# Two stages of a convolution-attention-expert kernel: a reordered landmark pipeline and unequal expert chunks

## The chip, the cores and the metric

The kernel runs on one NeuronCore of a Trainium2 chip. The metric is device microseconds from the first to the last instruction of one launch, the median of several runs. The engines go by the names of the profile: PE (TensorE), PEld (its weight loads), DVE (VectorE), ACT (ScalarE), POOL (GpSimd), SP (the queue that issues most transfers).

## The reference

The input is 32 images of 16 x 16 positions and 128 channels in float32: 8192 rows, 64 row tiles of 128. Three residual layers follow each other: window attention after a group norm, Nystrom (landmark) attention after a layer norm, and a mixture of experts after a layer norm. The change touches the second and the third.

```python
# landmark attention, per image (256 rows) and per head (8 heads of 16)
q_l = q.reshape(b, HEADS, M, l, DIM_HEAD).mean(3)     # 64 landmarks, averages of 4 rows
k_l = k.reshape(b, HEADS, M, l, DIM_HEAD).mean(3)
attn1 = softmax(q @ k_l.T); attn2 = softmax(q_l @ k_l.T); attn3 = softmax(q_l @ k.T)
out = attn1 @ moore_penrose_iter_pinv(attn2) @ (attn3 @ v) + conv33(v)
# experts: 8 of them, each row goes to its best two
topk_vals, topk_idx = top_k(x @ Wg + bg, 2)
out = sum over the two of softmax(topk_vals) * ((silu(a) * g) @ W2 + b2),  a, g = split(x @ W1 + b1)
```

## The kernel before

The stages run one after the other, each in a block of its own with a barrier behind it: window attention, norm statistics, landmarks, value convolution, pseudo-inverse, attend, norm statistics, experts. Within a stage every engine has its own program, written out in full; engines meet at semaphores only.

**Landmarks.** A loop of ticks handles one image per tick, with later steps of earlier images mixed in. For image n DVE normalises two row tiles (`norm`, L796); PE transposes them (`transpose_h`, L711); ACT copies them out with the layer norm's scale and shift (`copy_h`, L902); DVE sums each four columns and scales by a quarter (`mean_h`, L832 and L834); PE projects keys and landmark queries (`project_k`, L736 and L737), queries (`project_q`, L741) and values (`project_v`, L758). The scores of all heads against 256 keys and 64 landmark keys are four matmuls j of 32 rows each (two heads to a matmul), into four PSUM banks (`sims`, L703), issued as two groups of two. DVE takes the maxima (`maxima`, L817 and L818), ACT exponentiates and sums rows (`exp`, L928 and L929). PE transposes the 256-key part (`transpose_p3`, L719), multiplies it with the values (`values`, L749; the output is transposed), transposes the result back (`transpose_y`, L765), and DVE scales it by the reciprocal sums. POOL normalises the 64-key part (L953) and prepares the residual (L959 to L963).

**Experts.** The 64 row tiles are cut into 4 chunks of 16. A chunk is routed: ACT normalises rows (L1594), PE transposes them (L1516) and computes logits (L1525), DVE finds each row's two experts and a slot in a list sorted by expert (L1662 to L1740; the last gives the indices). POOL scatters the rows to that list in DRAM, two indirect transfers per row tile (L1817). The list is padded to tiles of 256 slots, 2 x 16 x 128 / 256 + 7 = 23 per chunk, 92 in all. A loop of steps handles one such tile per step: load, transpose (L1538), up (L1546, L1550), ACT's silu, DVE's product (L1763), down (L1558), DVE's bias and copy (`finish_y`, L1770), store. Chunk 0 is routed ahead of the loop, each other chunk in the steps of the chunk before it. When a chunk's tiles are stored, POOL gathers its rows back, two indirect transfers per row tile into 6 buffers (L1825), and DVE adds them to the residual (`put_together`, L1781) at fixed steps, two row tiles at a time; SP writes the output. POOL's program is: scatter 0, 1, 2, gather 0, scatter 3, gather 1, 2, 3.

Of the kernel before, what the change touches and what calls it, by code (L numbers as in the profile page):

```python
# [7 lines left out]
F32 = mybir.dt.float32  # L8
# [4 lines left out]
P = 128  # L13
IMGS = 32
TOK = 256
TILES = IMGS * TOK // P

# [600 lines left out]
def landmarks(nc, a, keep):  # L618

    LKEYS = TOK + LM  # L620
    with ExitStack() as ctx:
# [8 lines left out]
        v_all, a_all, y_all, kl_all, q_dram = (keep[k] for k in ("v", "attn2", "y", "kl", "q_dram"))  # L630
        w = sb("w", [P, 3 * P])
# [4 lines left out]
        hsum = sb("hsum", [P, LM])  # L636
# [4 lines left out]
        sums = [sb(f"sums{i}", [P, 2 * LP]) for i in range(2)]  # L641
        rs = [sb(f"rs{i}", [P, 2 * LP]) for i in range(2)]
# [3 lines left out]
        rsum, rmax, cmax = sb("rsum", [P, LP]), sb("rmax", [P, LP]), sb("cmax", [P, LP])  # L646
        yT = sb("yT", [P, P])
        cr, crr = sb("cr", [P, 2]), sb("crr", [P, 2])

        ht_ps = ps("ht", [P, 512])  # L650
        qk_ps = ps("qk", [P, 512])
        v_ps = ps("v", [P, 512])
        pt_ps = ps("pt", [P, 2, 2, P])
        sim_ps = ps("sim", [P, LP, 512])
        block = ctx.enter_context(nc.Block())

        TICKS = range(IMGS + 3)
# [10 lines left out]
        def vals(n):  # L668
            return v_all[:, n * TOK:(n + 1) * TOK].rearrange("p (c d) -> p c d", c=2)

        @block.sync
        def _(sp):
# [5 lines left out]
            sp.dma_start(halves[:, :], a["halves"]).then_inc(s["c_loaded"], 16)  # L678

# [11 lines left out]

        CONSTS = 16 * 6

        @block.tensor
        def _(pe):
            def sims(n, g):
                if g == 0:
                    pe.wait_ge(s["qlx_done"], n + 1)
                    pe.wait_ge(s["k_done"], n + 1)
                at_least(pe, s["pair_done"], LP * (n - 1) + 2 * g + 2)  # L700
                for j in range(2 * g, 2 * g + 2):
# [5 lines left out]
            def transpose_h(n):  # L707
                pe.wait_ge(s["hn_ready"], n + 1)
                at_least(pe, s["q_done"], n)
# [1216 lines left out]
```

## Time and profile before

| what | value |
|---|---|
| median of 3 runs | 1590.43 us (1587.4 to 1591.35) |
| the profiled execution's own time | 1590.64 us |
| its span, first to last instruction | 1588.9 us |
| PE / DVE / ACT / POOL busy | 80% / 61% / 53% / 44% of the span |
| mean granted clock of TensorE | 0.895 |
| landmark stage | 411.3 to 643.6 us of the span |
| expert stage | 1106.9 to 1588.9 us of the span |

Busy shares are averages over eight stages with different limits, so each stage is read by itself. Times in rows are microseconds from the span's start unless they say ns. A bracket at the end of a row says how long the engine sat idle before it and which engine's instruction ended that.

### The profile page before, as it was taken

What the parts mean: (1) busy time and instruction counts of PE and PEld (TensorE: products, weight loads), DVE (VectorE), ACT (ScalarE), POOL (GpSimd) and SP (SyncE); (2) the same over time, 40 slices, a digit from 0 to 9 for tenths busy, and PEclk for the clock granted to TensorE, in tenths of its full rate; (3) what the DMA queues carried; (4) which work ended last, traced back from release to release, by engine and by line L of the source; (5) the groups of instructions that cost most, each with busy time, mean ns of one, the idle gap of its engine ahead of it and who ended that gap; (6) DMA issues with size and microseconds to landing.
All of it is one profiled execution on the core that took longest, in us unless ns stands there. A gap on an engine that the chain in (4) does not pass through costs nothing. (4 is left out here: it accounts for less than half of the span.)

```text
span 1588.9 us, 44297 instructions
## 1 busy us (share of the span) xinstructions
PE 1272.0 (80%) x16894; PEld 1022.9 (64%) x16894; DVE 970.5 (61%) x2461; ACT 839.3 (53%) x2146; POOL 696.8 (44%) x792
## 2 busy tenths in 40 slices
PE   5888988899589998879999997996229856959960
PEld 2566656666366665469889896885218855859860
DVE  2566666767488887147787787996306516535542
ACT  1455556556477887245545553565126743636640
POOL 2344344434243443027456472321340775773635
PEclk9999999999699999889899897998559987979985
DMA  3000000000100000083000001111312333534532
GB/s 43 26 25 21 26 25 26 22 26 9 56 21 22 21 21 22 0 223 86 4 3 4 3 4 33 35 39 28 99 53 68 103 100 100 151 108 137 148 92 66
DMA packets 144445, 83.40 MB, mean 52 GB/s; under 512 B 39104, under 2 KB 139008, under 8 KB 144256
## 3 DMA queue, kind: packets, MB, share of 16 engines
q1 hardware_dynamic: 127616, 59.75, 13.6%
q0 software_dynamic: 8192, 16.79, 3.7%
q10 hardware_dynamic: 8448, 4.20, 0.9%
q8 instruction: 136, 2.23, 0.6%
q14 instruction: 53, 0.43, 0.1%
HBM read 35.60 MB, written 40.89 MB: 48 GB/s over the span
## 5 line engine op out<-in xcount | busy, mean ns | idle before, releaser
L1168 POOL TENSOR_TENSOR pi_base<-pi_wy,pi_lin 128x320 f32<-128x320 f32 x192 | 159.4, 871 | 156.2 <-ACT pi_lin L1133 156.2
L524 POOL TENSOR_TENSOR wa_sc<-wa_sc,wa_mx 128x1024 f32<-128x1024 f32 x64 | 121.8, 1902 | 206.1 <-DVE wa_mx L339 206.1
L1817 POOL DMA_INDIRECT x_sorted<-moe_vn,moe_idx x128 | 124.7, 974 | 129.2 <-DVE moe_idx L1740 91.1
L1763 DVE SCALAR_TENSOR_TENSOR moe_act<-moe_g,moe_ws,moe_sil 128x256 f32<-128x256 f32 x184 | 80.4, 479 | 162.4 <-ACT moe_sil L1613 156.9
L1825 POOL DMA_INDIRECT moe_gb<-y_sorted,moe_idx x128 | 122.6, 958 | 104.5 <-DMA y_sorted<-moe_yo 48.5
L1558 PE MATMUL moe_y<-moe_ws,moe_act 128*128 128x128 f32 x736 | 100.9, 282 | 53.8 <-DVE moe_yo L1770 53.7
L1558 PEld LDWEIGHTS moe_y<-moe_ws,moe_act 128*128 128x128 f32 x736 | 98.2, 197 | 61.8 <-DVE moe_act L1763 56.8
L1148 DVE SCALAR_TENSOR_TENSOR pi_cub<-pi_ps,pi_wy 128x320 f32<-128x320 f32 x192 | 94.4, 492 | 64.1 <-ACT pi_lin L1133 45.4
L1132 ACT ACTIVATE pi_w<-pi_ps 128x256 f32<-128x256 f32 x192 | 87.0, 453 | 86.6 <-PE pi_ps L1073 86.6
L1607 ACT ACTIVATE moe_xT<-moe_tr 128x256 f32<-128x256 f32 x92 | 35.3, 384 | 157.5 <-PE moe_tr L1538 156.9
L1073 PE MATMUL pi_ps<-pi_wy 64*64 64x80 f32 x3072 | 112.6, 231 | 5.2 <-issue 5.2
L333 DVE TENSOR_TENSOR wa_sc<-wa_s,wa_bm 128x512 f32<-128x512 f32 x128 | 82.2, 684 | 53.5 <-PE wa_s L216 53.5
L1073 PEld LDWEIGHTS pi_ps<-pi_wy 64*64 64x64 f32 x3072 | 109.7, 134 | 5.8 <-issue 5.8
L1079 PE MATMUL pi_ps<-pi_cub,pi_w 64*64 64x80 f32 x3072 | 111.0, 229 | 2.5 <-issue 2.5
L1079 PEld LDWEIGHTS pi_ps<-pi_cub,pi_w 64*64 64x64 f32 x3072 | 108.2, 133 | 2.9 <-issue 2.9
L1546 PE MATMUL moe_a<-moe_xT,moe_ws 128*128 128x256 f32 x368 | 100.0, 396 | 0.0
L1133 ACT ACTIVATE pi_lin<-pi_ps 128x320 f32<-128x320 f32 x192 | 99.1, 516 | 0.0
L1550 PE MATMUL moe_g<-moe_xT,moe_ws 128*128 128x256 f32 x368 | 96.8, 386 | 0.0
L238 PEld LDWEIGHTS wa_o<-wa_vx,wa_pT 128*64 128x64 f32 x2048 | 67.5, 138 | 42.4 <-ACT wa_onT L436 30.1
L238 PE MATMUL wa_o<-wa_vx,wa_pT 128*64 128x18 f32 x2048 | 69.8, 210 | 26.9 <-ACT wa_pT L430 26.9
L1781 DVE SCALAR_TENSOR_TENSOR keep_t<-moe_gb,moe_wt,keep_t 128x128 f32<-128x128 f32 x128 | 39.6, 348 | 84.3 <-DMA moe_gb<-y_sorted,moe_idx 84.3
L1623 ACT ACTIVATE moe_ws<-moe_w_all 128x772 f32 x92 | 78.0, 847 | 22.5 <-issue 22.5
(222 smaller groups left out, 3140.2 us busy)
## 6 DMA issues: line engine op xcount, KB each, us to landing
x_sorted<-pi_zeros SPq DMA_DIRECT2D x8, 1472.0 KB
moe_xr<-x_sorted SPq DMA_DIRECT2D x92, 128.0 KB
y_sorted<-moe_yo SPq DMA_DIRECT2D x92, 128.0 KB, 1.8
wa_x_in<-in_x ACTq DMA_DIRECT2D x16, 256.0 KB, 2.8
wa_kx<-wa_kT SPq DMA_DIRECT2D x256, 16.0 KB
q_scratch<-lm_qs SPq DMA_DIRECT2D x32, 128.0 KB
at_qT<-q_scratch SPq DMA_DIRECT2D x32, 128.0 KB, 2.1
out<-keep_t SPq DMA_DIRECT2D x32, 128.0 KB
```

What stands on the lines that cost most here:

```text
L238: m = pe.matmul(o_ps[64 * w:64 * w + 64, c:c + 2 * (HD + 1)], pT[u % 2][:, j, 64 * w:64 * w + 64], vx[k % 2][:, 2 * u + w, j, :, :], start ...
L524: pool.tensor_tensor(sc[u][:, :, :], sc[u][:, :, :], mx[u][:, :].unsqueeze(2).to_broadcast([P, HEADS, E]), ALU.subtract).then_inc(s["sub_d ...
L1073: m = pe.matmul(prod(i, WID)[r, j, :], wy[i][r, j, 0:LM], wy[i][r, j, :], start=True, stop=True)
L1079: m = pe.matmul(prod(i, WID)[r, j, :], w2[i][r, j, :], cub[i][r, j, :], start=True, stop=True)
L1133: act.activation(flat(lin[i]), bank[i][:, 0:LP * WID], ACT.Copy, scale=15.0 / 13.0).then_inc(s[f"lin_done{i}"], 1)
L1148: dve.scalar_tensor_tensor(out=flat(cub[i]), in0=bank[i][:, 0:LP * WID], scalar=-1.0 / 7.0, in1=flat(wy[i]), op0=ALU.mult, op1=ALU.add).th ...
L1168: pool.tensor_tensor(base[i][:, :, :], wy[i][:, :, :], lin[i][:, :, :], ALU.subtract).then_inc(s[f"base_done{i}"], 1)
L1546: m = pe.matmul(a_ps[i % 2][:, f, :], ws[i % WS][:, P * f:P * f + P], xT[i % 2][:, :], start=True, stop=True)
L1550: m = pe.matmul(g_ps[i % 2][:, f, :], ws[i % WS][:, DFF + P * f:DFF + P * f + P], xT[i % 2][:, :], start=True, stop=True)
L1558: m = pe.matmul(y_ps[:, P * b:P * b + P], act_in[i % 2][:, f, P * b:P * b + P], ws[i % WS][:, 2 * DFF + P * f:2 * DFF + P * f + P], start= ...
L1817: pool.indirect_dma_start(out=x_sorted[c][:, :], out_offset=bass.IndirectOffsetOnAxis(ap=idx[:, k, CT * c + T:CT * c + T + 1], axis=0), in ...
L1825: pool.indirect_dma_start(out=gb[n % GB][:, :], out_offset=None, in_=y_sorted[c][:, :], in_offset=bass.IndirectOffsetOnAxis(ap=idx[:, k, C ...
```

## The change

In the landmark stage the order of each engine's program is new. The four score matmuls of an image are one group, and they wait until all exponentials of the image before are done. The projections run two images ahead of the scores. The averages come from PE: a matmul of the normalised rows with a constant `avg` of 128 x 32 beside each transpose. The value product keeps the attention part as the stationary operand and multiplies per head by 17 columns, the values and a column of ones, so that sums and results land untransposed and `transpose_y` goes; the sums of the 256-key exponentials on ACT go. `norm` moves from DVE to POOL, the copy of queries from ACT to DVE. The values are kept with 17 columns per head; convolution and attend read them with that stride.

In the expert stage the chunks have 8, 20, 24 and 12 row tiles (15, 27, 31 and 19 slot tiles, 92 as before). Chunks 0 and 1 are routed ahead of the loop, chunk 2 from step 1 and chunk 3 from step 17. The logits wait for one constant, not for all eight. There are 12 gather buffers, and the steps at which `put_together` runs are 36 to 41, 52 to 66, 80 to 94 and 94. POOL's order of scatters and gathers is the same.

```diff
 TILES = IMGS * TOK // P
+CHUNKS = (8, 20, 24, 12)
...
+        TICKS = range(-3, IMGS + 2)
...
+            def sims(n):
+                pe.wait_ge(s["qlx_done"], n + 1)
+                pe.wait_ge(s["k_done"], n + 1)
+                at_least(pe, s["pair_done"], LP * n)
+                for j in range(LP):
                     r = slice(32 * j, 32 * j + 32)
...
+                at_least(pe, s["hT_done"], n)
+                at_least(pe, s["y_done"], n - 4)
                 for c in range(2):
-                    m = pe.transpose(ht_ps[:, P * c:P * c + P], hn[n % 2][:, c, :], ident[:, :])
+                    pe.transpose(hy_ps[:, P * c:P * c + P], hn[n % 2][:, c, :], ident[:, :])
+                    m = pe.matmul(hy_ps[:, TOK + LM // 2 * c:TOK + LM // 2 * (c + 1)], hn[n % 2][:, c, :], avg[:, :], start=True, stop=True)
                 m.then_inc(s["hT_ready"], 1)
...
             def values(n):
+                pe.wait_ge(s["v_done"], n + 1)
+                pe.wait_ge(s["hT_done"], min(n + 5, IMGS))
+                        for hh in range(2):
+                            r = slice(64 * hh, 64 * hh + 64)
+                            m = pe.matmul(y_out()[r, j, :], p3T[n % 2][:, j // 2, j % 2, c, r], vals(n)[:, c, 2 * j + hh, :],
+                                          start=(c == 0), stop=(c == 1))
+                m.then_inc(s["y_ready"], 1)
...
             for n in TICKS:
                 if live(n):
+                    sims(n)
                 if live(n - 2):
                     transpose_p3(n - 2, 1)
+                if live(n - 1):
+                    column_sums(n - 1)
+                if live(n + 2):
+                    project_k(n + 2)
                 if live(n - 2):
+                    values(n - 2)
+                if live(n + 2):
+                    project_v(n + 2)
+                    project_q(n + 2)
+                if live(n - 1):
+                    transpose_p3(n - 1, 0)
+                if live(n + 3):
+                    transpose_h(n + 3)
...
             for n in TICKS:
+                if live(n - 1):
+                    reciprocals(n - 1)
+                if live(n + 1):
+                    copy_v(n + 1)
+                    spread_ql(n + 1)
                 if live(n):
+                    maxima(n, 0)
                 if live(n + 1):
+                    copy_q(n + 1)
                 if live(n):
                     maxima(n, 1)
+                if live(n - 1):
+                    row_sums(n - 1)
+                    column_max(n - 1)
+                if live(n - 2):
+                    scale_y(n - 2)
...
+                at_least(act, s["q_ready"], n - 1)
+                act.activation(hT[n % 2][:, :], hy_ps[:, 0:LKEYS], ACT.Identity, bias=ln_b[:, 0:1], scale=ln_w[:, 0:1]).then_inc(s["hT_done"], 1)
...
-                    act.activation(p3[b][:, j, :], sim_ps[:, j, 0:TOK], ACT.Exp, bias=nm[b][:, 0, j:j + 1], accum_out=sums[b][:, j:j + 1])
+                    act.activation(p3[b][:, j, :], sim_ps[:, j, 0:TOK], ACT.Exp, bias=nm[b][:, 0, j:j + 1])
                     act.activation(p2[b][:, j, :], sim_ps[:, j, TOK:LKEYS], ACT.Exp, bias=nm[b][:, 1, j:j + 1],
-                                   accum_out=sums[b][:, LP + j:LP + j + 1]).then_inc(s["pair_done"], 1)
+                                   accum_out=sums[b][:, j:j + 1]).then_inc(s["pair_done"], 1)
...
             for n in TICKS:
+                if live(n + 1):
+                    copy_k(n + 1)
                 if live(n - 2):
                     copy_p3(n - 2, 0)
+                if live(n + 2):
+                    copy_h(n + 2)
                 if live(n - 2):
                     copy_p3(n - 2, 1)
+                if live(n):
+                    exp(n, 0)
+                    exp(n, 1)
...
+            def norm(n):
+                at_least(pool, s["hT_ready"], n - 1)
+                for c in range(2):
+                    m = pool.tensor_scalar(hn[n % 2][:, c, :], rows(n, c), mean[:, 2 * n + c:2 * n + c + 1], rr[:, 2 * n + c:2 * n + c + 1],
+                                          ALU.subtract, ALU.mult)
+                m.then_inc(s["hn_ready"], 1)
...
+            norm(0)
             for n in TICKS:
+                if live(n - 1):
+                    normalise(n - 1)
+                if live(n + 1):
+                    keep_kl(n + 1)
+                if live(n + 4):
+                    norm(n + 4)
+                if live(n + 3):
+                    residual_base(n + 3)
...
-    CH, CT = 4, 16
     ST = 256
...
+    CTS, SLOT_TILES = CHUNKS, [ct + EXPERTS - 1 for ct in CHUNKS]
...
-    WS, XR, YO, GB = 3, 4, 3, 6
+    WS, XR, YO, GB = 3, 4, 3, 12
...
+        ROUTED_FROM = {2: 1, 3: 17}
+        PUT_FROM = (BEGIN[2] - 6, BEGIN[2] + 10, BEGIN[3] + 7, STEPS)
...
+        def rows_ahead(i, j):
+            return [(c, i - first - j) for c, first in ROUTED_FROM.items() if 0 <= i - first - j < groups(c)]
+
+        def part_ahead(i, j):
+            return [c for c, first in ROUTED_FROM.items() if i == first + groups(c) + j]
...
+            return [(c, q) for c in range(CH) for q in range(CTS[c] // 2) if i == min(PUT_FROM[c] + (3 * q + 1) // 2, STEPS - 1)]
...
-            for g in range(4):
+            pe.wait_ge(s["wg_loaded"], 16)
+            for g in range(groups(0)):
                 transpose_rows(0, g)
-                if g:
-                    logits(0, g - 1)
-            logits(0, 3)
+            for g in range(groups(0)):
+                logits(0, g)
+            transpose_rows(1, 0)
+            transpose_rows(1, 1)
+            for g in range(groups(1)):
+                logits(1, g)
+                if g + 2 < groups(1):
+                    transpose_rows(1, g + 2)
             counts(0)
+            counts(1)
             for i in range(STEPS):
...
+            for g in range(groups(1)):
+                normalise(1, g)
+                if g >= 1:
+                    copy_rows(1, g - 1)
+            copy_rows(1, groups(1) - 1)
             exp(0)
+            exp(1)
             for i in range(STEPS):
...
+            for c in range(2):
+                compare(c)
+                compare2(c)
+                ties(c)
+                ties2(c)
+                ranks(c)
+                choose(c)
+                place(c)
+                weigh(c)
...
+                for part, j in ((compare, 2), (compare2, 3), (ties, 3), (ties2, 4), (ranks, 4), (choose, 5), (place, 6), (weigh, 7)):
+                    for c in part_ahead(i, j):
...
+        "avg": ((p[:, None] // 4 == np.arange(LM // 2)) * 0.25).astype(np.float32),
```

## Rows read from the trace of the kernel before

**Rows 1.** Windows: length; busy PE, PEld, DVE, ACT, POOL; clock; DMA share; GB/s
```profile
520.00:540.00 20.00, 18.22 (x166) 12.36 (x163) 16.68 (x54) 15.79 (x63) 8.37 (x15) 1.00 0.08 27
1000.00:1060.00 60.00, 58.02 (x978) 50.16 (x975) 58.89 (x113) 36.23 (x64) 17.37 (x32) 1.00 0.13 37
```
**Rows 2.** Timeline of PE, one landmark tick: start, duration, line, operation, count
```profile
507.26 0.44 PE L711 MATMUL lm_ht<-keep_ident,lm_hn 128*128 128x128 f32 x2
...
508.07 0.67 PE L749 MATMUL lm_v<-lm_p3T,keep_v 128*32 128x128 f32 x16
509.32 0.81 PE L736 MATMUL lm_qk<-lm_hT,lm_w 128*128 128x320 f32 x2 [0.59 <-DVE lm_hT L834]
...
512.75 0.33 PE L765 MATMUL lm_v<-keep_ident,lm_yT 128*128 128x128 f32 x1
513.00 0.81 PE L703 MATMUL lm_sim<-lm_kc,lm_qlx 32*128 32x320 f32 x4
513.74 0.44 PE L711 MATMUL lm_ht<-keep_ident,lm_hn 128*128 128x128 f32 x2
```
**Rows 3.** Timeline of PE in the attend stage
```profile
1029.42 1.13 PE L1254 MATMUL at_o<-keep_y,at_pT 128*64 128x34 f32 x32
1030.47 0.71 PE L1261 MATMUL at_y<-at_w_out,at_onT 128*128 128x128 f32 x4
1031.12 0.73 PE L1225 MATMUL at_sim<-at_klx,at_qT 32*128 32x128 f32 x16
```
**Rows 4.** Landmark instructions by line, 520 to 600 us: busy, mean ns, idle before
```profile
L817 DVE TENSOR_REDUCE lm_nm<-lm_sim 128x2 f32<-128x512 f32 x25 | 17.3, 692 | 4.3 <-PE lm_sim L703 3.9
...
L796 DVE TENSOR_SCALAR lm_hn<-keep_t,keep_mean,keep_rr 128x128 f32<-128x128 f32 x24 | 12.0, 540 | 0.0
...
L953 POOL TENSOR_TENSOR keep_attn<-lm_p,lm_rs 128x256 f32<-128x256 f32 x13 | 8.0, 613 | 45.9 <-DVE lm_rs L804 45.9
...
L854 DVE COPY keep_v<-lm_v 128x256 f32<-128x256 f32 x12 | 5.1, 424 | 7.5 <-PE lm_v L758 7.5
```
**Rows 5.** Timeline of the expert stage up to the first scatter
```profile
1107.24 6.26 ACT L1594 ACTIVATE moe_vn<-keep_t,moe_nmr,keep_rstd 128x128 f32<-128x128 f32 x16 [2.62 <-DVE moe_nmr L1784]
...
1112.93 1.97 PE L1516 MATMUL moe_tr<-keep_ident,moe_vn 128*128 128x128 f32 x8 [12.27 <-DMA moe_steps<-in_steps]
...
1117.34 1.72 PE L1525 MATMUL moe_rt<-moe_wg,moe_vT 128*128 128x8 f32 x8
...
1123.33 0.29 DVE L1662 TENSOR_TENSOR moe_lg<-moe_rt,moe_bg 128x128 f32<-128x128 f32 x1 [16.12 <-PE moe_rt L1525]
...
1135.80 1.31 POOL L1817 DMA_INDIRECT x_sorted<-moe_vn,moe_idx  x1 [36.81 <-DVE moe_idx L1740]
```
**Rows 6.** Timeline: last scatter of chunk 0, first tile, later scatters
```profile
1175.29 0.96 POOL L1817 DMA_INDIRECT x_sorted<-moe_vn,moe_idx  x1 [0.30 <-issue]
...
1179.68 1.23 PE L1538 MATMUL moe_tr<-keep_ident,moe_xr 128*128 128x128 f32 x4 [48.31 <-DMA moe_xr<-x_sorted]
...
1194.92 0.42 DVE L1770 TENSOR_TENSOR moe_yo<-moe_y,moe_b 128x256 f32<-128x256 f32 x1
...
1227.03 0.95 POOL L1817 DMA_INDIRECT x_sorted<-moe_vn,moe_idx  x1 [50.79 <-DVE moe_idx L1740]
...
1272.23 0.96 POOL L1817 DMA_INDIRECT x_sorted<-moe_vn,moe_idx  x1 [3.46 <-DVE moe_idx L1740]
```
**Rows 7.** Timeline of DVE: a wait for the first gathers, two finished tiles
```profile
1315.18 0.35 DVE L1781 SCALAR_TENSOR_TENSOR keep_t<-moe_gb,moe_wt,keep_t 128x128 f32<-128x128 f32 x1 [25.86 <-DMA moe_gb<-y_sorted,moe_idx]
...
1460.72 0.42 DVE L1770 TENSOR_TENSOR moe_yo<-moe_y,moe_b 128x256 f32<-128x256 f32 x1
...
1537.45 0.42 DVE L1770 TENSOR_TENSOR moe_yo<-moe_y,moe_b 128x256 f32<-128x256 f32 x1 [1.42 <-PE moe_y L1558]
```
**Rows 8.** Timeline of POOL: first and last gather of chunk 3
```profile
1540.39 0.94 POOL L1825 DMA_INDIRECT moe_gb<-y_sorted,moe_idx  x1 [23.47 <-DMA y_sorted<-moe_yo]
...
1579.08 0.94 POOL L1825 DMA_INDIRECT moe_gb<-y_sorted,moe_idx  x1 [0.30 <-issue]
```

More of the change, by code:

```diff
@@ L640, in landmarks @@
         nm = [sb(f"nm{i}", [P, 2, LP]) for i in range(2)]
-        sums = [sb(f"sums{i}", [P, 2 * LP]) for i in range(2)]
-        rs = [sb(f"rs{i}", [P, 2 * LP]) for i in range(2)]
+        sums = [sb(f"sums{i}", [P, LP]) for i in range(2)]
+        rs = [sb(f"rs{i}", [P, LP]) for i in range(2)]
         p3 = [sb(f"p3{i}", [P, LP, TOK]) for i in range(2)]
@@ L1425, in experts @@
         block = ctx.enter_context(nc.Block())
-        HALF = 12
-        ORDER = [(T + d, k) for T in range(0, CT, 2) for k in range(2) for d in range(2)]
         STEPS = NT + 3
-        def chunk_start(i):
-            return i < NT and i % SLOT_TILES == 0
-        def ahead(i, j):
-            c, at = divmod(i - j, HALF)
-            return c + 1 if i >= j and at == 0 and c + 1 < CH else None
+        ROUTED_FROM = {2: 1, 3: 17}
+        PUT_FROM = (BEGIN[2] - 6, BEGIN[2] + 10, BEGIN[3] + 7, STEPS)
@@ new lines, in by_tile, with by_expert, pairs, both @@
+        def by_tile(buf, ct):
+            return buf[:, 0:ct * EXPERTS].rearrange("p (t e) -> p t e", t=ct)
+        def by_expert(buf, ct):
+            return buf[:, 0:ct * EXPERTS].rearrange("p (e t) -> p e t", e=EXPERTS)
+        def pairs(buf, ct):
+            return buf[:, 0:ct * EXPERTS * EXPERTS].rearrange("p (t e f) -> p t e f", t=ct, e=EXPERTS)
+        def both(buf, ct):
+            return buf[:, 0:2 * EXPERTS * ct].rearrange("p (k e t) -> p k e t", k=2, e=EXPERTS)
+        def groups(c):
+            return CTS[c] // 4
@@ new lines, in _ @@
+            sp.dma_start(bg[:, :], bass.AP(tensor=a["L1_ffn_bg"].tensor, offset=0, ap=[[0, P], [1, EXPERTS]])).then_inc(s["rank_loaded"], 16)
+            sp.dma_start(lower[:, :, :], a["lower"]).then_inc(s["rank_loaded"], 16)
+            sp.dma_start(before[:, :], a["before"]).then_inc(s["sum_loaded"], 16)
+            sp.dma_start(ones[:, :], a["ones"]).then_inc(s["sum_loaded"], 16)
+            sp.dma_start(seg[:, :], a["seg"]).then_inc(s["c_loaded"], 16)
+            sp.dma_start(steps[:, :], a["steps"]).then_inc(s["c_loaded"], 16)
@@ L1571, in _ @@
                     transpose_x(i)
-                for g in range(4):
-                    c = ahead(i, 1 + g)
-                    if c is not None:
-                        transpose_rows(c, g)
-                    c = ahead(i, 2 + g)
-                    if c is not None:
-                        logits(c, g)
+                for c, g in rows_ahead(i, 1):
+                    transpose_rows(c, g)
+                for c, g in rows_ahead(i, 2):
+                    logits(c, g)
                 if 0 <= i - 1 < NT:
                     up(i - 1)
-                c = ahead(i, 9)
-                if c is not None:
+                for c in part_ahead(i, 5):
                     counts(c)
```

421 lines of the change are left out of this document (173 added, 248 removed).

## The prediction

> **What bounds the kernel now.** I read the windows by stage first, then the timeline of PE in one landmark tick, then the expert stage by the timelines of the engine that was last.
>
> The landmark stage is bound by PE. In a steady stretch of 20 us PE is busy 18.22 us at a granted clock of 1.00, which is 2.4 GHz; DVE 16.68, ACT 15.79, POOL 8.37 [rows 1]. One tick lasts 513.74 - 507.26 = 6.48 us [rows 2]. So per tick DVE works 16.68 / 20 x 6.48 = 5.40 us, ACT 5.12 and POOL 2.71. PE's one regular hole is 0.59 us ahead of the key projection, where it waits for DVE's averages [rows 2].
>
> The expert stage is bound by no engine for long. The steady pace is PE's: 27 tiles from 1460.72 to 1537.45, 2.84 us each, gathers added in on the way [rows 7]; 92 tiles at that pace are 261 us of a stage of 482. The rest is what the reader should see in the rows: 32 scatters ahead of the first tile (1135.80 to 1179.68) [rows 5, 6]; POOL idle for 50.79 us until the next indices [rows 6]; DVE standing 25.86 us in its program for gathers that were queued behind a scatter, with PE behind it [rows 7]; POOL idle 23.47 us at the end and then 32 gathers alone [rows 8]. A scatter costs POOL (1175.29 - 1135.80) / 31 = 1.27 us, a gather (1579.08 - 1540.39) / 31 = 1.25 us [rows 5, 6, 8]. 128 of each are 323 us, more than the tiles need. So POOL is the engine to keep fed, and the forecast follows its queue.
>
> **Landmark stage, per tick.** Removed from PE: the wait of 0.59 us; the transpose of y, 513.00 - 512.75 = 0.25 us [rows 2]. Scores: today two groups of two row tiles take 513.74 - 513.00 = 0.74 us each [rows 2], 1.48 in all. The attend stage sends its scores to four row tiles in turn, 16 records of 128 columns in 0.73 us [rows 3], 2.8 columns per ns; a pair today gives 4 x 320 / 0.74 = 1.7. The eight records of 320 columns would take 0.91 us at attend's rate, 0.74 if four cost what two do, 1.48 if only two overlap. I take 0.85, nearest to attend, whose form it is.
>
> Values: before 509.32 - 508.07 - 0.59 = 0.66 us [rows 2]. After, 32 records with 64 weight columns and 17 moving ones; attend's product has 32 records of that form with 34 and takes 1030.47 - 1029.42 = 1.05 us [rows 3]. I take 1.05, +0.39; at least 0.66 if the shorter moving side counts. Averages: four records more, each with 128 weight columns. The logits, 8 such records with 8 columns, take 1.72 us at 1.2 GHz [rows 5], so 0.107 each at 2.4 GHz and 0.43 for four; at least 0.1 if the weights load behind other work. I take 0.43.
>
> New tick: 6.48 - 0.59 - 0.25 - 1.48 + 0.85 + 0.39 + 0.43 = 5.83 us, 0.65 less, 20.8 us over 32 images. Bounds: 5.3 to 6.9.
>
> What hides the rest. The average's scaling, the transpose's copy and the two norms of 0.540 us leave DVE and a copy like that of the values, 0.424, comes [rows 4]: below 5.40 - 1.08 + 0.42 = 4.74 us. ACT loses the query copy and four sums, so stays below 5.12. POOL takes two norms of 128 elements; its multiply of 256 takes 0.613 us [rows 4], so I charge 0.61 for each at most: 3.9 us of 5.83. The scores now wait for the last exponential of the image before, since all four banks are rewritten at once. The chain scores, first maxima, exponentials closes in about ACT's own 5 us: ACT does its copies while PE makes the scores and DVE the first maxima (0.692 and a shorter one [rows 4]), and DVE's second half runs under the first exponentials. If PE reaches the scores late, nothing else is late; if ACT does, sims(n) holds the rest of PE's queue.
>
> Fill: three lead ticks in place of one, so PE transposes and projects two more images before the first scores, but the last ticks have none. I charge 2 us, with one constant more to load. Landmarks: -19 us, between -33 and +16.
>
> The values' stride costs nothing I can see: in attend DVE is busy 58.89 of 60 us and POOL, which reads them, 17.37 [rows 1]. If its add doubled, DVE would still be last.
>
> **Expert stage, times of the old trace.** Start: PE waited until 1112.93 for the last constant, while ACT's normalising began at 1107.24 and takes 0.39 us a row tile, 1.57 per group of four [rows 5]. PE may now start near 1110. But the counts of chunk 0 stand behind the logits of chunk 1 in PE's program: 7 groups instead of 4. Four took 1123.33 - 1112.93 = 10.4 us, 2.6 each [rows 5]; seven end at 1128.2. DVE has ranked chunk 0 by then; counts and placing remain, which I put at 4.6 of the 12.5 us that stood between logits and first scatter [rows 5]. First scatter: 1132.8, 3 us earlier (1130 to 1136).
>
> Chunk 0 has 16 scatters, not 32: the last starts at 1132.8 + 15 x 1.27 = 1151.9. The first tile follows 4.39 us behind, and its result 15.24 us later [rows 6], less the 1.57 us of a group of normalising that no longer stands in step 0: first result at 1170.0, 25 us earlier. Chunk 1 is routed by DVE while POOL scatters chunk 0, so POOL goes on without a pause until 1203.
>
> Then POOL waits for chunk 2's indices. Before, 1227.03 - 1194.92 = 32.1 us passed from the first result to chunk 1's first scatter, seven results on; 32.1 - 7 x 2.84 = 12.2 us of it was routing 16 row tiles. Chunk 2 is placed at step 13, not 10, and has 24: 1170.0 + 10 x 2.84 + 1.5 x 12.2 = 1216.7. POOL has idled 13 us. SP's load of tile 15 stands at step 12 and waits for chunk 1's scatters, with the stores behind it; they land near 1206, and step 12 comes at about 1170 + 9 x 2.84 + 11 = 1207, so nothing stands long.
>
> From here POOL is never out of work until chunk 2's tiles are done: 48 scatters 61.0, 16 gathers 20.0, 24 scatters 30.5, 40 gathers 50.0 bring it to 1378.2. (Gather 0's thirteenth transfer needs a buffer freed at step 36, with scatter 3 behind it; POOL comes there at 1293, DVE at 1170 + 33 x 2.84 + 27 = 1291.) Step 66 adds the last of these 40, about 1.7 us behind; nine tiles at 2.84 and the store (1540.39 - 1537.45 = 2.9 us from result to gather [rows 7, 8]) let gather 2 begin at 1378.2 + 1.7 + 25.6 + 2.9 = 1408.4. By PE alone, tile 72 would be done at 1170 + 72 x 2.84 + 36 / 16 x 12.2 = 1402, so the two run nearly level. Then 72 gathers without a gap: the last starts at 1408.4 + 71 x 1.25 = 1497.2. Before, the end came 1588.9 - 1579.08 = 9.8 us after it [rows 8]. End 1507.0: -82 us. Bounds: -90 (POOL's wait gone, PE's pace rules) to -60 (rivals below).
>
> **Sum.** The execution took 1590.64 us, 0.2 above the median. 1590.64 - 19 - 82 = 1489.6; I forecast 1489 us. About 0.3%, 5 us, is what a measurement can tell from no change.
>
> **Rivals.** *Scores or their loop give the gain back.* For it: all four banks wait for one engine's last exponential, and ACT's 5.12 us plus unhidden maxima and signals could reach 6.4. Against: DVE and ACT both lose work. The tick then stays at 6.48: 1590.64 + 2 - 82 = 1511. The same if row tiles overlap only in pairs. The Trainium skill, TensorEngine Tiling (Array Packing), PSUM Bottleneck, says that after tiling speeds up TensorE the PSUM copy may become the bottleneck. By that rule this rival holds; the old trace neither shows nor excludes it, as PE is last there.
>
> *POOL's transfers stretch under DVE's work.* From 1227.03 to 1272.23 - 3.46 = 1268.77, 32 scatters beside routing took 1.304 us each, not 1.27 [rows 6]. If routing of larger chunks also runs 50% longer than scaled, 18.3 / 2 = 9 us, and all 240 later transfers cost 0.04 more, 10 us: 1508. The Trainium skill, SBUF - State Buffer, SBUF: two separate sides, says that VectorE in a two-port mode keeps GpSimd from writing descriptors. The trace agrees in sign, by 0.03 us a scatter.
>
> *More is gained.* Averages and values at their lower ends, -32, and POOL's wait shorter, -86: 1472.
>
> *Slower: POOL becomes the landmark bound.* Against: 0.613 us for a larger operation. It decides once the tick exceeds 6.48 + 82 / 32 = 9.04 us, where the landmarks lose what the experts gain. POOL's other work is 2.71, so two norms must take 6.3 us, 3.15 each, five times the row. At 3.5 each the tick is 9.71: 1590.64 + 32 x 3.23 - 82 = 1612.
>
> *The change does nothing.* If DVE's fixed steps for adding gathers stand ahead of them again, the 25.86 us and more come back and both stages cancel: 1590.
>
> **Chances.** Forecast 0.63 (own range 1474 to 1505); loop 0.14; stretched transfers 0.12; more 0.06; slower 0.03; nothing 0.02. The range 1470 to 1515 leaves out the last two and the tails, some 0.15. Faster 0.95, same 0.02, slower 0.03.
>
> **What would show it.** The tick from one h transpose to the next at 5.8 us, no wait for averages, score groups of 0.85 us for eight records, y products near 1.05; POOL about 60% busy there. First tile 23 us earlier in its stage; one POOL wait for indices of about 13 us and one for stored tiles of about 30; 24 gathers at the end. A tick above 6.4, or DVE waiting tens of us for a gather, makes the forecast wrong.

## The result, and the profile after

The kernel after the change takes 1484.8 us (median of 4 runs, 1479.57 to 1489.57) where the kernel before took 1588.91 beside it: a ratio of 0.9347, 95% interval 0.9307 to 0.9387. The forecast was 1489 us in a range of 1470 to 1515. The profiled execution took 1483.54 us with a span of 1481.8, 107.1 less than that of before.

Stage lengths in us, each from its first constant load to the next stage's, the last to the end of the span (landmarks end at DVE's last reciprocal):

| stage | before | after | difference | forecast |
|---|---|---|---|---|
| start of the landmarks | 411.3 | 408.9 | -2.4 | 0 |
| landmarks | 232.2 | 207.3 | -24.9 | -19 |
| value convolution and pseudo-inverse | 323.3 | 324.9 | +1.7 | 0 |
| attend and norm statistics | 140.2 | 140.3 | +0.1 | 0 |
| experts | 482.0 | 400.4 | -81.6 | -82 |

The windows of after answer to [rows 1] (length; busy PE, PEld, DVE, ACT, POOL; clock; DMA share; GB/s). PE is now busy without a hole, DVE has fallen from 16.68 to 13.46, POOL risen from 8.37 to 14.62; attend is as it was.

```profile
520.00:540.00 20.00, 20.00 (x243) 16.37 (x244) 13.46 (x49) 16.66 (x57) 14.62 (x26) 1.00 0.07 22
1000.00:1060.00 60.00, 58.02 (x988) 50.27 (x988) 58.89 (x113) 36.35 (x64) 16.36 (x31) 1.00 0.12 35
```

PE's timeline of one landmark tick (start, duration, line) answers to [rows 2]: 527.63 - 521.97 = 5.66 us where it was 6.48. Eight score records take 0.75 us from start to the next start, the values 1.04, and the four records of averages 0.14 and 0.24 in two pairs. No bracket stands in it, so nothing is waited for.

```profile
521.97 0.82 PE L708 MATMUL lm_sim<-lm_kc,lm_qlx 32*128 32x320 f32 x8
522.72 0.66 PE L726 MATMUL lm_pt<-keep_ident,lm_p 128*128 128x128 f32 x4
...
524.54 1.11 PE L758 MATMUL lm_hy<-keep_v,lm_p3T 128*64 128x17 f32 x32
525.58 0.71 PE L766 MATMUL lm_vq<-lm_w,lm_hT 128*128 128x128 f32 x4
...
527.00 0.27 PE L717 MATMUL lm_hy<-keep_ident,lm_hn 128*128 128x128 f32 x1
527.11 0.31 PE L718 MATMUL lm_hy<-lm_avg,lm_hn 128*128 128x32 f32 x2
527.25 0.31 PE L717 MATMUL lm_hy<-keep_ident,lm_hn 128*128 128x128 f32 x1
527.39 0.31 PE L718 MATMUL lm_hy<-lm_avg,lm_hn 128*128 128x32 f32 x2
527.63 0.82 PE L708 MATMUL lm_sim<-lm_kc,lm_qlx 32*128 32x320 f32 x8
```

Two lines of the landmark stage of after, 520 to 600 us (busy, mean ns, idle before), answer to [rows 4]: the norm that moved costs POOL 792 ns, where the charge was 0.61 us at most.

```profile
L938 POOL TENSOR_SCALAR lm_hn<-keep_t,keep_mean,keep_rr 128x128 f32<-128x128 f32 x22 | 17.2, 792 | 0.8
...
L932 POOL TENSOR_TENSOR keep_attn<-lm_p,lm_rs 128x256 f32<-128x256 f32 x14 | 8.6, 612 | 21.5 <-DVE lm_rs L797 21.5
```

The head of the expert stage of after answers to [rows 5]. The stage starts at 1081.43. PE's logits of chunk 1 end at 1101.87; DVE stands 8.38 us for the counts behind them; the first scatter comes 24.77 us into the stage, 4.1 earlier than before.

```profile
1098.45 3.42 PE L1541 MATMUL moe_y<-moe_wg,moe_vT 128*128 128x8 f32 x16
...
1102.94 0.29 DVE L1747 TENSOR_TENSOR_SCAN moe_incl<-moe_seg,moe_rt 128x64 f32<-128x64 f32 x1 [8.38 <-PE moe_rt L1550]
...
1106.20 1.31 POOL L1850 DMA_INDIRECT x_sorted<-moe_vn,moe_idx  x1 [32.73 <-DVE moe_idx L1775]
```

POOL's later course answers to [rows 6, 8]: last scatter of chunk 0, chunk 2's first scatter behind its wait, first gather of chunk 2, last gather. These two waits are all of over 1.5 us that POOL has left; the last 72 gathers run from 1381.42 to 1470.61 at 1.256 us.

```profile
1126.83 0.96 POOL L1850 DMA_INDIRECT x_sorted<-moe_vn,moe_idx  x1 [0.30 <-issue]
...
1190.84 0.95 POOL L1850 DMA_INDIRECT x_sorted<-moe_vn,moe_idx  x1 [7.14 <-DVE moe_idx L1775]
...
1381.42 0.94 POOL L1858 DMA_INDIRECT moe_gb<-y_sorted,moe_idx  x1 [28.27 <-DMA y_sorted<-moe_yo]
...
1470.61 0.94 POOL L1858 DMA_INDIRECT moe_gb<-y_sorted,moe_idx  x1 [0.30 <-issue]
```

And the first tile on PE and its result on DVE, 1131.43 and 1143.20:

```profile
1131.43 1.25 PE L1557 MATMUL moe_tr<-keep_ident,moe_xr 128*128 128x128 f32 x4 [15.21 <-DMA moe_xr<-x_sorted]
...
1143.20 0.41 DVE L1804 TENSOR_TENSOR moe_yo<-moe_y,moe_b 128x256 f32<-128x256 f32 x1
```

### The profile page after: what moved, and what is told of

Read it like the earlier page. It is cut to its first block and busy times, and to the rows that moved or that the text cites. A ratio compares the mean times of both kernels' runs of the same rounds, so it can differ in the third digit from the quotient of the medians.

```text
span 1481.8 us, 45417 instructions
## 1 busy us (share of the span) xinstructions
PE 1257.4 (85%) x17502; PEld 1039.1 (70%) x17502; DVE 922.6 (62%) x2366; ACT 819.3 (55%) x1984; POOL 748.9 (51%) x856
## 5 line engine op out<-in xcount | busy, mean ns | idle before, releaser
L1850 POOL DMA_INDIRECT x_sorted<-moe_vn,moe_idx x128 | 131.0, 1024 | 78.3 <-DVE moe_idx L1775 39.9
L1565 PE MATMUL moe_a<-moe_xT,moe_ws 128*128 128x256 f32 x368 | 96.9, 386 | 1.4 <-ACT moe_ws L1646 1.4
L1144 DVE SCALAR_TENSOR_TENSOR pi_wy<-pi_base,pi_ps 128x320 f32<-128x320 f32 x192 | 81.2, 482 | 5.5 <-PE pi_ps L1070 4.4
L437 ACT ACTIVATE wa_onT<-wa_o 128x128 f32<-128x128 f32 x64 | 17.8, 278 | 115.6 <-PE wa_o L245 83.7
```

Source lines behind the costliest of these rows:

```text
L1565: m = pe.matmul(a_ps[i % 2][:, f, :], ws[i % WS][:, P * f:P * f + P], xT[i % 2][:, :], start=True, stop=True)
L1850: pool.indirect_dma_start(out=x_sorted[c][:, :], out_offset=bass.IndirectOffsetOnAxis(ap=idx[:, k, FIRST[c] + T:FIRST[c] + T + 1], axis=0) ...
```

## The experiments

The theory is the forecast's: two independent gains, one of PE's tick, one of POOL's queue in the expert stage. The rivals: cross effects between the stages; the unequal sizes as the whole of the expert gain; a score gain that doesn't come from four row tiles at once; POOL as a cover that was not needed or not enough. The expert stage is given by its own length, which repeats within 1.5 us over five kernels that share its code (399.0 to 400.5).

**Each stage alone.** The functions of one stage from after, the rest from before.

```diff
-landmarks, value_conv, attend of before, values in rows of 16
+landmarks, value_conv, attend of after, values in rows of 17
```

> Landmark stage, value convolution and attend as after the change, experts as before. Theory (the two stages' gains are independent and add up): the landmark stage takes 207 us where it took 232, a tick 5.66 us; the convolution, which reads values with a stride of 17, loses 1.7 us; the expert stage stays at 482 us: 1590 - 25 + 2 = 1567 us. Rival (the expert stage gains from something that the landmark stage leaves, or the 25 us include an earlier start by chance): 1575 us or more, or an expert stage that differs from 482 us by over 3 us.

1564.37 us, ratio 0.9848 (0.9805 to 0.9891); landmarks 207.29 us, experts 482.33, as the theory said.

```diff
-experts of before, four chunks of 16
+experts of after, CHUNKS = (8, 20, 24, 12)
```

> Experts as after the change, all stages before them as before. Theory: the expert stage takes 400 us where it took 482, its first scatter 24.8 us after the stage's start, gather 2 some 300 us after it: 1590 - 82 = 1508 us. Rival (cross effects): an expert stage over 405 us.

1501.27 us, ratio 0.9462 (0.9427 to 0.9498); experts 399.87 us. The two savings, 1.5% and 5.4%, add to 6.9%; both together save 6.5%, within the intervals. So the gains are independent, and no cross effect is seen. But the same landmark code of before took 227.25 us here, not 232.2. Its ticks are 6.48 us from the fourth on, while in the profiled execution of before six ticks between 442 and 505 us took 7.1 to 7.3. In two of these, of 7.30 us, the granted clock was 0.77 in the mean. In the four of 7.09 us it was 1.00: there DVE's two norms took 1.45 us together, beside POOL's work on the residual, where they take 1.00 in a tick of 6.48, and PE then stood 0.45 us ahead of the value projection. One such tick, DVE's norms and PE's wait in before, then the norms in this run:

```profile
454.62 1.45 DVE L796 TENSOR_SCALAR lm_hn<-keep_t,keep_mean,keep_rr 128x128 f32<-128x128 f32 x2
```
```profile
456.37 0.68 PE L758 MATMUL lm_v<-lm_w,lm_hT 128*128 128x128 f32 x4 [0.45 <-issue]
```
```profile
454.64 1.00 DVE L797 TENSOR_SCALAR lm_hn<-keep_t,keep_mean,keep_rr 128x128 f32<-128x128 f32 x2
```

Between this run and the one before it the landmarks gain 227.25 - 207.29 = 20.0 us. The other 5 of the 24.9 in the table come from the longer ticks of that one execution of before. How often other executions of before had such ticks isn't known, as only this one and this run's have a trace.

**Counts of chunk 0 forward.**

```diff
             for g in range(groups(1)):
                 logits(1, g)
...
+                if g == 0:
+                    counts(0)
-            counts(0)
             counts(1)
```

> The kernel after the change, with the counts of chunk 0 moved in PE's program from behind all logits of chunk 1 to behind the first group of them. Theory (POOL's first scatter starts a chain, scatter, first tile, 73 tiles, 72 gathers, in which nothing waits for a fixed time): DVE's wait of 8.4 us for the counts goes, the first scatter comes 8 us earlier, and so does the end: 1476 to 1477 us. Rival (something else sets the first tile or chunk 2's indices, such as the expert weights' load or chunk 1's routing): the first scatter comes earlier, but the end by less than 3 us.

1478.31 us, ratio 0.9324 (0.9296 to 0.9351). The first scatter comes 16.51 us into the stage, 8.3 earlier; the stage takes 392.3 us, 8.1 less. The theory holds: the head of POOL's chain is handed on to the end in full, and the rival's "less than 3 us" falls. The change had paid 8 us for routing two chunks in one go.

**Adds of chunk 1 later.**

```diff
-        PUT_FROM = (BEGIN[2] - 6, BEGIN[2] + 10, BEGIN[3] + 7, STEPS)
+        PUT_FROM = (BEGIN[2] - 6, BEGIN[2] + 15, BEGIN[3] + 7, STEPS)
```

> The kernel after the change, with the steps at which DVE adds chunk 1's gathered rows moved from 52 to 66 to 57 to 71. Theory (these adds stand at fixed steps, DVE waits in them for gathers, and PE waits for DVE: 13.4 us of PE's time until tile 72): the waits of DVE for gathers between step 52 and 66 go, PE reaches the end of chunk 2 some 10 us earlier, gather 2 starts 10 us earlier, POOL waits for free buffers for up to 10 us in gather 1 and still ends it before: the end 10 us earlier, 1475 us. Rival (PE waits there only because it has slack, or POOL's wait for buffers is handed on to gather 2): within 3 us of the kernel after, 1485 us.

1479.04 us, ratio 0.9317 (0.9286 to 0.9348); stage 394.2 us, 6.2 less, not 10. The waits from the first result to gather 2 (us, times, longest), first of DVE and PE in after:

```profile
DVE keep_t L1815 <- DMA moe_gb<-y_sorted,moe_idx: 10.6, 11, 1.8
```
```profile
PE moe_y L1579 <- DVE moe_yo L1804: 13.4, 8, 2.9
```

then of PE in this kernel, where DVE's wait for gathers is gone:

```profile
PE moe_y L1579 <- DVE moe_yo L1804: 7.9, 5, 2.7
```

So PE's waits fell by 13.4 - 7.9 = 5.5 us. Of these, 3.8 are three waits from 1332 to 1352 us, beside the adds of chunk 1. The other 1.7 are not the adds': they are one wait beside the routing of chunk 2, of 2.91 us in after and 1.24 here, and it is 1.26 in the run of scores in two groups below, whose adds are those of after. The 7.9 that are left stand beside the routing of chunks 2 and 3 and were wrongly put down to the adds. That the adds' steps cost the 6.2 us is shown, as nothing else was edited; by which waits they cost more than 3.8 is not. POOL's wait ahead of gather 2 fell from 28.27 to 16.91.

**Equal chunks, then the old adds as well.**

```diff
-CHUNKS = (8, 20, 24, 12)
+CHUNKS = (16, 16, 16, 16)
-        PUT_FROM = (BEGIN[2] - 6, BEGIN[2] + 10, BEGIN[3] + 7, STEPS)
+        PUT_FROM = (BEGIN[2] - 19, BEGIN[2] + 9, BEGIN[3] + 7, STEPS)
```

> The kernel after the change with four chunks of 16 row tiles (23 slot tiles each) and with the adds' first steps set so that they follow POOL's queue at this size (27, 55, 76, 95). All else of the new order stays: two chunks routed ahead of the loop, 12 buffers, adds behind the gathers. Theory (the sizes carry part of the gain, the order the rest): 32 scatters stand ahead of the first tile, which comes 23 us later; the tail has 64 gathers behind tile 68; the last chunk's 23 tiles end later than gather 2: an expert stage of some 423 us in place of 400, 1505 us. Rival one (the unequal sizes are the whole of it): a stage of 475 us or more, 1560 us. Rival two (POOL's total work decides whatever the sizes): under 410 us, 1493 us.

1503.73 us, ratio 0.9484 (0.9435 to 0.9533); stage 421.3 us, as the theory said; both rivals fall.

```diff
-    WS, XR, YO, GB = 3, 4, 3, 12
+    WS, XR, YO, GB = 3, 4, 3, 6
-            if i == min(PUT_FROM[c] + (3 * q + 1) // 2, STEPS - 1)
+            if i == min(BEGIN[c + 1] + 4 + 2 * q, STEPS - 1)
```

> The kernel of equal chunks again (16 row tiles each, two chunks routed ahead of the loop), now with the adds of before: at steps 27, 29 to 41, 50 to 64, 73 to 87 and 94, into 6 buffers. What is left of the change in this stage is that chunk 1 is routed ahead of the loop and that the logits wait for one constant. Theory (before, chunk 1's late indices made POOL late, and so DVE's fixed adds waited; with chunk 1 routed ahead POOL is early enough): the stage loses 10 to 20 us against 421, mostly in the adds of chunk 1 from step 50 on: about 436 us, 1519 us in all; the 46 us between this and 482 are then the early routing. Rival (the adds' steps and buffers are the larger part): 455 us or more, 1540 us.

1523.21 us, ratio 0.9606 (0.9565 to 0.9647); stage 442.2 us, 6 over the estimate. DVE waits 24.0 us for gathers, once for 15.02, where it waited 4.4 us with the new steps:

```profile
1340.89 0.35 DVE L1815 SCALAR_TENSOR_TENSOR keep_t<-moe_gb,moe_wt,keep_t 128x128 f32<-128x128 f32 x1 [15.02 <-DMA moe_gb<-y_sorted,moe_idx]
```

With these two the 81.6 us of the stage are parted, as steps from before to after in this order: 482.0 to 442.2 for the earlier routing, 39.8; to 421.3 for the adds' steps and 12 buffers, 20.9; to 400.4 for the sizes, with the adds' steps fitted to them, 20.9. The sizes are a quarter of it. The earlier routing is more than chunk 1 ahead of the loop and the earlier logits: chunk 2 is routed from step 1 and chunk 3 from step 17 in this run too, where the kernel before began them at steps 12 and 24. What each of these is worth wasn't tried.

**Scores in two groups of two.**

```diff
-                    sims(n)
+                    sims(n, 0)
                 if live(n - 2):
                     transpose_p3(n - 2, 1)
+                if live(n):
+                    sims(n, 1)
```

> The kernel after the change with the four score matmuls issued as two groups of two row tiles, the second group behind the transposes of the second half; the signal to DVE stays behind the second. Theory (four row tiles stream at once, so eight records take what four take): each group takes 0.74 us, the tick grows from 5.66 to about 6.4, the landmark stage by 31 x 0.74 = 23 us: 1508 us on a chip where the kernel after takes 1485. Rival (the time goes by the columns streamed, or pairs overlap with the transposes next to them): two groups of 0.38 us, tick 5.66 to 5.8, at most 5 us.

1508.63 us, ratio 0.9515 (0.9482 to 0.9547); landmarks 231.33 us, 24.0 more. PE's timeline: tick 528.71 - 522.32 = 6.39 us, 0.73 more than after. Four records take 0.74 us from start to next start, twice, where eight took 0.75 in after.

```profile
522.32 0.81 PE L709 MATMUL lm_sim<-lm_kc,lm_qlx 32*128 32x320 f32 x4
523.06 0.65 PE L728 MATMUL lm_pt<-keep_ident,lm_p 128*128 128x128 f32 x4
523.64 0.81 PE L709 MATMUL lm_sim<-lm_kc,lm_qlx 32*128 32x320 f32 x4
524.38 0.40 PE L739 MATMUL lm_kc<-lm_halves,keep_attn 128*64 128x2 f32 x8
...
528.71 0.81 PE L709 MATMUL lm_sim<-lm_kc,lm_qlx 32*128 32x320 f32 x4
```

So, issued back to back, the second pair runs in the first one's time, and this one regrouping is worth more than the whole landmark gain of 20 us; the columns' rival falls.

**The norm back on DVE, and three times on POOL.**

```diff
@@ POOL's loop
-                if live(n + 4):
-                    norm(n + 4)
@@ DVE's loop, last in the tick
+                if live(n + 4):
+                    norm(n + 4)
```

> The kernel after the change with the layer norm's two instructions per image back on DVE, at the end of its tick. Theory (PE is the bound at 5.66 us a tick, DVE works 4.71 of it, POOL's norm is covered): DVE gets 1.08 us more, 5.79 a tick, so the bound passes to DVE: tick 5.8 to 5.9, landmark stage +4 to +8 us. Rival (the move to POOL was needed for nothing, DVE has slack in the same place): tick 5.66, 0 us. Rival two (POOL's norm of 0.79 us delays PE): tick shorter than 5.66.

1477.71 us, ratio 0.9328 (0.9299 to 0.9358). The theory falls, its first rival holds: the tick stays at 529.26 - 523.59 = 5.67 us, and the stage takes 204.91 us, 2.4 less than after. DVE's timeline shows why: the two norms take 0.60 us together, not 1.08.

```profile
522.37 0.60 DVE L849 TENSOR_SCALAR lm_hn<-keep_t,keep_mean,keep_rr 128x128 f32<-128x128 f32 x2
```

The 540 ns of [rows 4] are the mean of two sorts: of the 24 norms, 12 took 0.33 us and 12 took 0.745 to 0.75, the latter beside POOL's work. At 529.20 in before a pair took 1.00 us while POOL added to the residual; here POOL is idle at that moment. The 2.4 us stand in the fill: the first scores start 16.1 us after the stage's start instead of 18.5, and in its first 18 us the granted clock was 0.64 in the mean, not 0.50. That the move of the norm caused this isn't shown: with the norm on POOL, in the run of equal chunks, the clock was 0.64 there too and the first scores came at 16.2, but the clock fell once more and the stage took 207.3 us.

```diff
+                for c in range(4):
+                    pool.tensor_scalar(hx[4 * (n % 2) + c][:, :], rows(n, c % 2), mean[:, 2 * n + c % 2:2 * n + c % 2 + 1], rr[:, 2 * n + c % 2:2 * n + c % 2 + 1],
+                                       ALU.subtract, ALU.mult)
                 for c in range(2):
```

> The kernel after the change with POOL's two norm instructions per image issued three times, the added four into scratch tiles that nothing reads. Theory (POOL's program of one tick takes 4.5 us from its first instruction to the next tick's wait, of which the norm is 1.57; PE hides it up to 5.66): with 3.14 us more POOL needs 7.65 us and becomes the bound: tick 7.3 to 7.7, landmark stage 50 to 64 us longer, about 1540 us. Rival (POOL has another 1.6 us in hand behind its wait for DVE, or DVE and PE run ahead in the two buffers): under 6.5 us a tick, less than 27 us. The price of the prediction's slower rival would need 9.04 us a tick, over three times this much work.

1543.11 us (one run); landmarks 271.6 us, 64.3 more. POOL's timeline: one image each 537.51 - 530.04 = 7.47 us, without a wait.

```profile
530.04 3.12 POOL L939 TENSOR_SCALAR lm_hx<-keep_t,keep_mean,keep_rr 128x128 f32<-128x128 f32 x4
533.14 1.57 POOL L942 TENSOR_SCALAR lm_hn<-keep_t,keep_mean,keep_rr 128x128 f32<-128x128 f32 x2
...
537.51 3.12 POOL L939 TENSOR_SCALAR lm_hx<-keep_t,keep_mean,keep_rr 128x128 f32<-128x128 f32 x4
```

POOL does become the bound where its rows add up to more than PE's tick; the change stays some 1.2 us under that point (5.66 less the 4.5 from 521.28 to 525.79 in POOL's timeline of after).

**Which DVE work delays POOL's transfers.** Three instructions of one form behind each of four adds among the last gathers: q = 0 a product, 1 a reduction, 2 a copy, all within SBUF, 3 a product with PSUM.

```diff
                 for c, q in finishing(i):
                     put_together(c, q)
+                    if c == CH - 1 and q < 4:
+                        probe(q)
```

> The kernel after the change with work added on DVE among the last adds, while POOL issues the last chunk's gathers: three long instructions of one form behind each of the first four pairs of adds, all float32 on 128 partitions: a product of 1280 elements with both operands in SBUF, a sum over groups of 8 of 1280 elements, a copy of 1280 elements, a product of 512 elements with one operand in PSUM. Nothing reads what they write. Theory (a DVE instruction that reads two SBUF operands of float32, or copies, holds something that POOL's issue of an indirect transfer needs, as the four scatters of 2.5 us beside the comparisons suggest): gathers beside the first form take up to 2.4 us in place of 0.94, beside the sum and the PSUM product 0.94. Rival (any long DVE instruction delays them): all four forms stretch them. Rival two (the stretch comes from DRAM or queue traffic at that moment): none does.

1482.5 us (one run). The gathers of POOL beside each form, and DVE's forms under them:

```profile
1444.44 4.68 DVE L1837 TENSOR_TENSOR moe_eq<-moe_gt 128x1280 f32<-128x1280 f32 x3
1445.44 1.30 POOL L1879 DMA_INDIRECT moe_gb<-y_sorted,moe_idx  x1 [0.30 <-issue]
...
1450.32 4.66 DVE L1839 TENSOR_REDUCE moe_rank<-moe_gt 128x160 f32<-128x1280 f32 x3
1451.53 0.95 POOL L1879 DMA_INDIRECT moe_gb<-y_sorted,moe_idx  x1 [0.30 <-issue]
...
1455.94 2.68 DVE L1841 COPY moe_eq<-moe_gt 128x1280 f32<-128x1280 f32 x3
1457.19 1.56 POOL L1879 DMA_INDIRECT moe_gb<-y_sorted,moe_idx  x1 [0.30 <-issue]
...
1461.93 2.26 DVE L1843 TENSOR_TENSOR moe_eq<-moe_gt,moe_a 128x512 f32<-128x512 f32 x3
1462.79 0.94 POOL L1879 DMA_INDIRECT moe_gb<-y_sorted,moe_idx  x1 [0.30 <-issue]
```

Product and copy within SBUF stretch a gather from 0.94 to 1.30 and 1.56 us; the reduction, as long as the product, and the product with PSUM don't. The other gathers beside each form agree: 1.29 and 1.30 beside the products, 1.61 beside a copy, 0.94 to 0.98 beside the reductions, 0.94 beside the product with PSUM. Both rivals fall; the stretch is of a form, not of any work. It stays below the 2.4 us of the theory, as each gather here began only some 0.5 us ahead of a product's end.

**All moves together.** First both moves of the chain, with the adds of chunk 2 one step later:

```diff
+                if g == 0:
+                    counts(0)
-            counts(0)
-        PUT_FROM = (BEGIN[2] - 6, BEGIN[2] + 10, BEGIN[3] + 7, STEPS)
+        PUT_FROM = (BEGIN[2] - 6, BEGIN[2] + 15, BEGIN[3] + 8, STEPS)
```

> The kernel after the change with the counts of chunk 0 moved forward and the adds of chunk 1 at steps 57 to 71, those of chunk 2 at 81 and later. Theory (both gains lie on the same chain, one ahead of the first tile, one between it and tile 72): expert stage 400.4 - 8.1 - 6.2 = 386 us, 14 us faster than the kernel after, about 1469 us. Rival (POOL's gather 1 now ends too late, so one gain eats the other): 392 us or more, 1476 us.

1471.31 us, ratio 0.9289 (0.9256 to 0.9321); stage 388.1 us, 12.3 less than after, 2 short of the sum.

```diff
-        PUT_FROM = (BEGIN[2] - 6, BEGIN[2] + 15, BEGIN[3] + 8, STEPS)
+        PUT_FROM = (BEGIN[2] - 3, BEGIN[2] + 15, BEGIN[3] + 8, STEPS)
-  (compare, 2), (compare2, 3), (ties, 3), (ties2, 4), (ranks, 4), (choose, 5), (place, 6), (weigh, 7)
+  (compare, 2), (compare2, 3), (ties, 4), (ties2, 5), (ranks, 6), (choose, 7), (place, 8), (weigh, 9)
@@ PE
-                for c in part_ahead(i, 5):
-                    counts(c)
                 if 0 <= i - 2 < NT:
                     down(i - 2)
+                for c in part_ahead(i, 7):
+                    counts(c)
@@ ACT
-                for c in part_ahead(i, 5):
+                for c in part_ahead(i, 8):
                     exp(c)
```

> The kernel of both moves (counts forward, adds later) with three further moves: the norm on DVE; the seven parts of a chunk's routing on DVE spread over one step each, its counts behind the product of PE's step and its exponential on ACT two steps behind DVE's choice; the first adds three steps later. Theory (PE waited 7.9 us for DVE beside routing, and ACT for the exponential's operand; POOL has 17 us to spare before gather 2): tile 72 comes 6 us earlier, the landmark stage is 2.4 us shorter: about 1463 us. Rival (chunk 2's indices come two steps later, POOL then reaches gather 2 late): 1471 us or more.

1465.1 us, ratio 0.9238 (0.9217 to 0.9259); stage 383.1 us, landmarks 204.85. With the norm on DVE as above it is the fastest version run, about 1.2% below the change itself (0.9238 / 0.9347). POOL still waits 17.03 us ahead of gather 2, so PE's 73 tiles set that point and POOL's 72 gathers what follows.

## Why the prediction was right, and where its steps missed

Forecast times of the expert stage are moved by the stage's new start, 1106.94 - 1081.43 = 25.5 us. Where two times stand together, the first is the forecast and the second was measured.

- *Tick, 5.83 forecast, 5.66 measured.* The wait for averages is gone. Values: 1.05 and 1.04. Scores: 0.85 and 0.75, at the lower bound where four row tiles cost what two did; the rate of [rows 3] was the wrong neighbour, the pair's own 0.74 in [rows 2] the right one. Averages: 0.43 and 0.38. By these prices the forecast's own sum gives 6.48 - 0.59 - 0.25 - 1.48 + 0.75 + 0.38 + 0.38 = 5.67.
- *Fill, +2 forecast, +9 measured: the term that missed most.* From the stage's start to the first scores it is 18.46 us in after, 11.17 in the run of the old landmarks. From the last scores to the end it is 16.2 against 14.3. Between first and last scores of 32 images it is 172.64 against 201.79, 29.15 less; 31 ticks at 0.82 make 25.4 of it, and the rest lies in shorter ticks at both ends. 29.15 - 7.3 - 1.9 = 20: two terms were off by 7 to 8 us in opposite directions, and that their sum, -19, met -20.0 was luck. The lead ticks run at a granted clock of 0.50 (window 409 to 427), with key projections of 1.43 us in place of 0.81; three of them cost more than one. How long that clock lasts varies: in eight executions of this landmark code the first scores came 16.1 to 18.5 us after the start.
- *Cover on DVE, ACT and POOL.* POOL's norm was priced at 0.61 at most and costs 0.79; the tick's POOL work is 14.62 / 20 x 5.66 = 4.14 us, not 3.9, and its busy share 73%, not 60; still hidden. The forecast's 1.08 us for DVE's two norms is 0.60 where POOL is idle, and DVE did not need to be rid of them: the run with them on DVE has the same tick.
- *The scores' loop.* Where PE has little else to do, the loop of scores, maxima and exponentials shows its own length: 432.26 - 427.32 = 4.94 us, with PE waiting for ACT (here the granted clock was 0.99).

```profile
427.32 0.82 PE L708 MATMUL lm_sim<-lm_kc,lm_qlx 32*128 32x320 f32 x8
...
432.26 0.82 PE L708 MATMUL lm_sim<-lm_kc,lm_qlx 32*128 32x320 f32 x8 [1.03 <-ACT lm_p L911]
```

  So it closes in the forecast's 5 us, below PE's 5.66, and this rival fails by 0.7 us a tick. By the Trainium skill, TensorEngine Tiling (Array Packing), PSUM Bottleneck, the copy out of PSUM may become the bottleneck after tiling; the trace shows it only in those thin ticks.
- *Values' stride at no cost.* Right for attend (140.3 and 140.2). In the value convolution eight heads take 24.8 us instead of 24.0 (first to last of ACT's copies, 629.25 to 654.06 and, with the old layout, in the run of the new experts alone, 646.26 to 670.30): 0.8 us that the forecast missed, as it looked at attend alone. The +1.7 of the table is no better known than that: the old layout took 323.3 us from the landmarks' end to attend in one execution and 325.8 in another, the new one 324.9 and, in the run of equal chunks, 323.2.
- *First scatter:* 1107.3 and 1106.2. *First tile:* 1130.8 and 1131.4, 22.7 us earlier in its stage. *First result:* 1144.5 and 1143.2. *Chunk 2's first scatter:* 1191.2 and 1190.8.
- *POOL's wait for these indices, 13 forecast, 7.1 measured.* The other side of the wait was late: chunk 1's last scatter starts at 1182.74, 6.7 us later than 55 steps of 1.27 from the first put it, 5.1 of it in four stretched scatters and 1.6 at the head (both below). The wait took up the 5.1, so they moved nothing at the end.
- *End of gather 1:* 1352.7 and 1353.2. *Gather 2:* 1382.9 and 1381.4, behind a wait of 28.27 us where 30 was said. *Last gather:* 1471.7 and 1470.6. *End:* 1481.5 and 1481.8.
- *"POOL is the engine to keep fed"* holds in two places, not throughout. The head of its queue sets the end (8.3 us earlier gave 8.1). Then it acts through DVE's fixed adds, as the forecast said, but more strongly: the forecast let them hold gather 2 back by 1408.4 - 1402 - 2.9 = 3.5 us, and moving them gave 6.2. Behind gather 1 POOL has 28 us to spare.
- *Stretched transfers, the rival of +19 us.* The stretch is real: the 128 scatters average 1024 ns, 974 in before. Most of it fell ahead of POOL's two waits, where it costs nothing. A part stands at the head: DVE ranks chunk 1 beside the scatters of chunk 0, whose starts span 1126.83 - 1106.20 = 20.63 us where 15 x 1.27 = 19.05 were forecast, so the first tile came 0.6 us late though the first scatter was 1.1 early. Its place is no average over all transfers: it depends on the form of DVE's work.

## What to carry to other kernels

When small matmuls go to separate row tiles, issue as many of them back to back as there are row tiles; split into two groups they paid twice, 0.73 us a tick here. Where a queue is fed in chunks, write down its head, its pauses and its tail as one chain, and price each edit by the pause that it reaches: 8 us at the head came through whole, 5 us ahead of a pause of 7 came to nothing. Adds or waits at fixed steps of another engine's program belong behind the queue's slowest course; a few steps' delay cost nothing and gave 6 us.

## What the runs showed of the hardware

A scatter or gather that POOL issues while DVE runs a float32 product, comparison or copy within SBUF waits for that instruction's end. In after, four scatters beside comparisons, a product and a sum of two operands, 1.75 or 1.76 us each, took up to 2.50 us and ended 0.83 us after them; the one that began under a reduction of 1.75 us took 0.96:

```profile
1167.15 1.76 DVE L1692 TENSOR_TENSOR moe_eq<-moe_lg 128x1536 f32<-128x1536 f32 x1
...
1176.30 1.75 DVE L1717 TENSOR_REDUCE moe_rank<-moe_gt 128x192 f32<-128x1536 f32 x1
```
```profile
1167.24 2.50 POOL L1850 DMA_INDIRECT x_sorted<-moe_vn,moe_idx  x1 [0.30 <-issue]
...
1177.40 0.96 POOL L1850 DMA_INDIRECT x_sorted<-moe_vn,moe_idx  x1 [0.30 <-issue]
```

The probe told the forms apart, and the place of the stretch too: there a gather ended 0.81 or 0.82 us after the product that it met, but 0.12 us after the copy. It goes the other way as well: a norm of 128 elements took DVE 0.34 us with POOL idle, and up to 0.77 in before beside POOL's work on the residual. POOL itself needs 0.79 for it.

The Trainium skill, SBUF - State Buffer, SBUF: two separate sides, describes the port pair that VectorE and GpSimd share as an exclusive lock for the whole instruction, taken by a VectorE operation in a two-port mode or, against a GpSimd operation that reads SBUF, with two SBUF inputs. The trace agrees with it for the four forms tried: 1.30 and 1.56 us beside product and copy, 0.95 and 0.94 beside the reduction and the PSUM product.
